# Value products of two heads in one stationary block, in two halves per batch; the sort's product on VectorE

### Which function is being tuned?

```python
scores = jnp.einsum('bqhd,bkhd->bhqk', q, k) * attn_scale[0]
scores = jnp.where(mask[None, None], -jnp.inf, scores)
attn = jax.nn.softmax(scores, axis=-1)
out = jnp.einsum('bhqk,bkhd->bqhd', attn, v).reshape(B, T, C)
return out @ Wo.T + bo
```

### Which lines change?

Two heads share one stationary block of 32 columns: the values of both (16 columns), two columns of ones, and zeros. The probabilities of both heads stream through it as 512 columns (later keys) and 256 columns (earlier keys); of the result each head uses its own 8 rows. A batch has two halves of four pairs instead of four groups of four heads, and each half fills the bank, is copied, transposed and divided by itself. The probabilities get a third buffer, the values a second one; the order on TensorE and ScalarE changes. In the sort, the product by the tile number moves from GpSimd to VectorE.

```diff
-            def weigh_values(b, g, u):
-                pe.wait_ge(pr_masked, 8 * b + 2 * g + 2)
-                if g == 0:
-                    wait(pe, pv_out, b)
...
-                            t_.matmul(dst[:, 0:SEQ], v_aug[:, 2 * u + 1, h, :], prob1[:, h % 8, :], start=(k == 0),
...
+            def weigh_values(b, half):
+                pe.wait_ge(pr_masked, 8 * b + 4 * half + 4)
+                wait(pe, pv_out, 2 * b + half)
+                dst = PV[:, :].rearrange("p (j q) -> p j q", j=2)
+                tile0 = 2 * (b % 2)
+                for keys in (1, 0):
+                    for band in range(BANDS):
+                        m = BANDS * half + band
+                        values = v_aug[:, b // 2 % 2, tile0 + keys, m, :]
+                        pair = slice(m % 2 * 2, m % 2 * 2 + 2)
+                        rows_of = slice(VCOL * band, VCOL * (band + 1))
+                        weights = probs(b, m // 2)[1 - keys][:, pair, :]
+                        ins = t_.matmul(dst[rows_of, :, 0:SEQ if keys else P], values, weights, start=(keys == 1),
+                                        stop=(keys == 0), skip_group_check=True)
...
# TensorE, one turn
-                    if has["prev"]:
-                        weigh_values(b - 1, 3, 1 - u)
                     if has["v"]:
                         project_v(n, r)
...
-                            if g == 2 and k == 0 and has["prev"]:
-                                att_transposes(b)
                             if g == 3 and k == 0 and has["prev2"]:
-                                router2(b)
+                                xn2_transposes(b)
                             if g == 3 and k == 1 and ahead:
                                 negmax_transposes(n if u == 0 else n + 1, 1 - u)
...
+                            if g == 3 and k == 1 and has["prev2"]:
+                                router2(b)
                         if g == 0:
...
-                                pv_transposes(b)
+                                pv_transposes(b, 0)
+                                weigh_values(b - 1, 1)
                         if g == 1:
-                                weigh_values(b, 0, u)
...
+                                pv_transposes(b, 1)
                         if g == 2:
-                                xn2_transposes(b)
-                                weigh_values(b, 1, u)
...
+                                att_transposes(b)
+                                weigh_values(b, 0)
-                        if g == 3:
-                                project_out(b)
-                                weigh_values(b, 2, u)
+                        if g == 3 and has["prev"]:
+                            project_out(b)
# ScalarE, one turn
-                        act.wait_ge(pv_done, 4 * b)
-                        s_.copy(pv_s[:, :, :], PV[:, :].rearrange("p (a q) -> p a q", a=2)).then_inc(pv_out, 1)
...
                         evac_xnT(n + 2, r)
+                    if has["prev"]:
+                        evac_values(b - 1, 1)
                     if has["main"]:
                         exps(b, 1, (0, 1))
...
                     if has["main"]:
-                        exps(b, 2, (1, 2))
...
+                        evac_values(b, 0)
                         exps(b, 3, (0,))
# the sort, VectorE
+                    dve.wait_ge(inv_slot, r * STEPS + step_ + 1)
+                    v_.tensor_tensor(slot_num[:, w, 1, :, :], slot_hot[:, w, :, :],
+                                     tile_no[:, INV * step_:INV * (step_ + 1)].unsqueeze(1).to_broadcast(
+                                         [P, SLOTS, INV]), ALU.mult).then_inc(inv_tile, 1)
```

More of the change, by code:

```diff
@@ L54 @@
 BANDS = P // VCOL
+DENOM = 2 * HD
+PROBS = 3
 RSQRT_GUESS = 0x5F3759DF
@@ L57 @@
 TWO_BF16_ONES = 1.0 + 127 / 2 ** 16
-X2_STEPS = 4
+X2_STEPS = 5
 def macaron(nc, x, wq, bq, wk, bk, wv, bv, wo, bo, attn_scale, macro_w, micro_w, gate_w, up_w, down_w, out,
@@ L68, in sem, with also @@
             return ctx.enter_context(nc.semaphore(name))
+        def also(name, shape, dt):
+            with nc.sbuf_tensor(name, shape, dt) as buf:
+                return buf
         bank = [ctx.enter_context(nc.psum_tensor(f"bank{i}", [P, 512], F32)) for i in range(8)]
@@ L117, in macaron @@
         pos = sb("pos", [P, NT], I32)
-        pos_i = sb("pos_i", [P, P, INV], I32)
         slot_f = sb("slot_f", [P, SLOTS])
@@ L136, in macaron @@
         slot_out = norm_space[:, 2 * C:2 * C + RING * XROW].rearrange("p (u c) -> p u c", c=XROW)
-        snT_hi = sb("snT_hi", [P, 2, P], F32R)
-        snT_lo = sb("snT_lo", [P, 2, P], F32R)
+        snT = also("snT", [P, 2, 2, P], F32R)
+        snT_hi, snT_lo = snT[:, 0, :, :], snT[:, 1, :, :]
+        prob0_third = sb("prob0_third", [P, 4, P])
         ffn_space = sb("ffn_space", [P, 6 * 512])
@@ L151, in macaron @@
         k_stack = [sb(f"k_stack{r}", [P, 2, HEADS, SEQ], BF16) for r in range(2)]
-        v_aug = sb("v_aug", [P, 4, HEADS, VCOL])
+        v_aug = sb("v_aug", [P, 2, 4, HEADS // 2, VCOL])
         maxs = sb("maxs", [P, 2, HEADS])
@@ L156, in macaron @@
         prob1 = sb("prob1", [P, 8, SEQ])
+        prob1_third = sb("prob1_third", [P, 4, SEQ])
         prob0 = sb("prob0", [P, 8, P])
         pv_s = sb("pv_s", [P, 2, SEQ])
+        pv_half = [pv_s[:, :, :], norm_space[:, 512:1024].rearrange("p (w t) -> p w t", w=2)]
         rden = sb("rden", [P, 2, HEADS])
@@ L275, in macaron @@
         slot_hot = hot_space[:, hot_at[1]:hot_at[2]].rearrange("p (w c u) -> p w c u", w=HOTS, u=INV)
+        pos_i = hot_space[:, 7168:8192].bitcast(I32).rearrange("p (c u) -> p c u", u=INV)
         onehot = pv_s[:, 0, :].rearrange("p (g t) -> p g t", g=GROUPS)
@@ L321, in use_b, with probs @@
         def use_b(b, j):
[L322 to L328, removed]
+            if b == 1:
+                return {0: 0, 1: 1, 2: 2, 5: 3}[j]
+            if b == BATCH + 1:
+                return 6 * b - 11 + j
+            return 6 * b - 8 + j
+        B_USES = use_b(BATCH + 1, 4) + 1
+        def probs(b, g):
+            slot = (4 * b + g) % PROBS
+            if slot == 2:
+                return prob1_third, prob0_third
+            return prob1[:, 4 * slot:4 * slot + 4, :], prob0[:, 4 * slot:4 * slot + 4, :]
         def stages(i, v):
@@ L418, in fill_stacks @@
                 sp.wait_ge(fill_ready, 1)
-                zeros = v_aug[64:KMAX, :, :, :].rearrange("p k h c -> p (k h c)")
+                zeros = v_aug[64:KMAX, :, :, :, :].rearrange("p r k h c -> p (r k h c)")
                 for r in range(2):
@@ L547, in fill_sources @@
                 step(g.memset(att[KMAX:KROWS, :, :, :], TWO_BF16_ONES))
-                step(g.memset(v_aug[:, :, :, :], 0.0))
+                step(g.memset(v_aug[:, :, :, :, :], 0.0))
                 pool.sem_inc(fill_ready, 1)
@@ L552, in ones_of_values @@
                 pool.wait_ge(stacks_ready, 16 * N_FILLS)
-                for g4 in range(HEADS // BANDS):
-                    k = g4 % 3
-                    step(g.memset(v_aug[:, :, BANDS * g4:BANDS * (g4 + 1), 9 * k + 8:9 * k + 9], 1.0))
+                columns = v_aug[:, :, :, :, :].rearrange("p r k h c -> p (r k h) c")
+                for j in range(2):
+                    step(g.memset(columns[:, :, DENOM + j * HD:DENOM + j * HD + 1], 1.0))
                 pool.sem_inc(ones_ready, 1)
@@ L577, in router @@
                         fill_sources(2 * i + 2)
[L579 to L590, removed]
             def ffn(r):
@@ L612, in ffn @@
                 pool.wait_ge(weights_lo, 1)
+                wait(pool, pv_done, 2 * BATCH * r)
                 step(g.memset(slot_rows[:, :, :], 0.0))
@@ L654, in mask_probs @@
                 pool.wait_ge(st_free, 12 * b + 3 * g4 + 2)
-                heads = slice(4 * (g4 % 2), 4 * (g4 % 2) + 4)
-                for k, some in ((2, prob1[:, heads, P:SEQ]), (3, prob0[:, heads, :])):
+                later, earlier = probs(b, g4)
+                for k, some in ((2, later[:, :, P:SEQ]), (3, earlier[:, :, :])):
                     pool.wait_ge(st_free, 12 * b + 3 * g4 + k)
@@ L693, in _ @@
             router()
-            sort(0)
             ffn(0)
@@ L697, in _ @@
             attention()
-            sort(1)
             ffn(1)
@@ L791, in evac_v @@
                 act.wait_ge(a_full, use_v(n) + 1)
[L792 to L797, removed]
+                wait(act, pv_done, 4 * n - 4)
+                src = BA[:, :].rearrange("p (t m c) -> p t m c", t=4, c=2 * HD)
+                s_.copy(v_aug[:, n % 2, :, :, 0:2 * HD], src).then_inc(a_free, 1)
             def evac_negmax(n, u):
@@ L817, in centre_x2 @@
             def centre_x2(b):
-                act.wait_ge(x2_step, X2_STEPS * (b - 1) + 3)
+                act.wait_ge(x2_step, X2_STEPS * (b - 1) + 4)
                 if b >= 2:
-                    act.wait_ge(b_full, use_b(b, 2) + 1)
+                    act.wait_ge(b_full, use_b(b, 3) + 1)
                 for k in range(2):
@@ L846, in exps @@
```

(113 more changed lines are left out.)

### What does the profiler show before the change?

How to read it: one execution, slowest core, us unless ns; L and a number is a source line. 1 busy time by engine, 2 the same in 40 slices (tenths; PEclk the granted TensorE clock), 3 DMA queues, 4 the chain that set the end, 5 groups by cost and what they waited for, 6 DMA issues and landing times.

```text
span 1104.8 us, 25756 instructions
## 1 busy us (share of the span) xinstructions
PE 913.9 (83%) x7798; PEld 682.6 (62%) x7798; DVE 783.8 (71%) x3866; ACT 549.2 (50%) x1342; POOL 597.4 (54%) x742
## 2 busy tenths in 40 slices
PE   7736999999935888888888888888884389999996
PEld 7724888888713555565555555656552268888885
DVE  5595666666656788887888888888874855556553
ACT  5432334333312667776677666776663323334332
POOL 4045666666432556665655556656331566667662
PEclk9999999999955999999999999999996589999998
DMA  9074111111085334444343333444300611111110
GB/s 279 1 157 106 44 43 47 45 44 44 28 206 136 104 99 104 117 110 109 104 106 98 105 91 100 115 117 103 103 3 1 157 43 43 43 40 48 43 42 18
DMA packets 77867, 92.40 MB, mean 84 GB/s; under 512 B 9284, under 2 KB 68364, under 8 KB 72488
## 3 DMA queue, kind: packets, MB, share of 16 engines
q1 hardware_dynamic: 69160, 73.62, 25.7%
q0 software_dynamic: 8576, 17.13, 5.7%
HBM read 58.74 MB, written 30.08 MB: 80 GB/s over the span
## 4 chain that ended last, share of the span: by engine, by line
PE 54%; DVE 23%; ACT 10%; DMA 6%; issue 5%; POOL 1%; SPq 1%; POOLq 0%; ACTq 0%; DVEq 0%
PE bank L1416 11%; DVE bank L1183 10%; PE bank L1370 6%; PE bank L1372 6%; PE bank L1371 5%; PE bank L1381 5%; ACT prob L857 4%; DMA q_stack<-negmaxT 4%; PE bank L1440 3%; DVE k_stack L1064 3%; DVE maxs L1183 2%; PE bank L1502 2%; PE bank L1321 2%; PE bank L1486 2%; PE bank L1445 2%
## 5 line engine op out<-in xcount | busy, mean ns | idle before, releaser
L1183 DVE CUSTOM_DVE_ANT_0 bank<-bank,mask_qk 128x256 f32<-128x256 f32 (+1 forms) x1024 | 330.8, 388 | 81.0 <-PE bank L1465 76.0
L658 POOL TENSOR_SCALAR_AFFINE_SELECT prob<-prob 128x512 f32<-128x512 f32 x256 | 158.4, 635 | 201.5 <-ACT prob L857 201.3
L857 ACT ACTIVATE prob<-bank 128x512 f32<-128x512 f32 x384 | 219.2, 606 | 39.9 <-PE bank L1481 25.9
L1149 DVE SCALAR_TENSOR_TENSOR ffn_space<-ffn_space,prob,bank 128x256 f32<-128x256 f32 x268 | 116.9, 477 | 143.9 <-ACT ffn_space L766 140.9
L762 ACT COPY ffn_space<-bank 128x256 f32<-128x256 f32 x268 | 86.7, 376 | 247.4 <-PE bank L1381 247.4
L600 POOL DMA_INDIRECT prob<-token_rows,ids x134 | 137.9, 1029 | 47.4 <-issue 43.7
L1416 PE MATMUL bank<-down_s,ffn_space 128*128 x1072 | 151.5, 284 | 1.3 <-ACT ffn_space L762 1.3
L1416 PEld LDWEIGHTS bank<-down_s,ffn_space 128*128 128x128 f32 x1072 | 129.9, 191 | 24.3 <-issue 22.5
L1183 DVE DVE_READ_ACCUMULATOR2_ANT maxs<- 128x1 f32 x1024 | 142.1, 139 | 0.0
L1481 PE MATMUL bank<-q_stack,k_stack 98*128 98x256 bf16 x512 | 98.5, 274 | 11.8 <-DMA q_stack<-negmaxT 11.4
L1465 PE MATMUL bank<-k_stack,q_stack 96*128 96x256 bf16 x512 | 95.9, 280 | 11.8 <-DMA k_stack<-qk_parts 9.2
(11 more groups left out here) (179 smaller groups left out, 1831.5 us busy)
## 6 DMA issues: line engine op xcount, KB each, us to landing
q_stack<-qk_parts SPq DMA_DIRECT2D x32, 576.0 KB
k_stack<-qk_parts SPq DMA_DIRECT2D x96, 192.0 KB
qk_parts<-ffn_space SPq DMA_DIRECT2D x64, 192.0 KB, 2.3
token_rows<-rows SPq DMA_DIRECT2D x16, 528.0 KB, 8.5
rows<-x SPq DMA_DIRECT2D x8, 520.0 KB, 7.2
rows<-in_x SPq DMA_DIRECT2D x8, 512.0 KB, 7.2
prob<-token_rows,ids POOLq DMA_INDIRECT x134, 2.6
x<-norm_space,ids POOLq DMA_INDIRECT x67, 2.3
```

The costliest lines, as they stand in the source:

```text
L658: g.affine_select(out=some, in_=some, compare_op=ALU.is_ge, fill=0.0, base=0, pattern=[[0, 4], [1, P]], channel_multiplier=-1).then_inc(pr ...
L857: s_.activation(dst, src[:, :], ACT.Exp).then_inc(st_free, 1)
L1149: ins = v_.scalar_tensor_tensor(hid[:, w, h], silu[:, w, h], slot_rows[:, u, W0 + e:W0 + e + 1], UP[w][:, h], ALU.mult, ALU.mult)
L1183: ins = v_.tensor_tensor_reduce(src[:, j * keys:(j + 1) * keys], src[:, j * keys:(j + 1) * keys], mask_qk[:, 0:keys], 1.0, LEAST, ALU.add, ...
```

### What were the times without the change?

| what | value |
|---|---|
| median of 3 runs | 1110.02 us (1108.95 to 1111.51) |
| the profiled execution | 1106.53 us, span 1104.8 us |
| busy over the span | TensorE 913.9 us (83%), VectorE 783.8 us (71%), GpSimd 597.4 us (54%), ScalarE 549.2 us (50%) |
| 600 to 700 us, inside attention (100 us) | TensorE 86.82, VectorE 84.64, ScalarE 70.31, GpSimd 58.80 us, granted clock 1.00 |
| second sort's one-hot comparisons in the chain | 15.34 us, 32 instructions |

### What happened to the run time?

Change in run time: +4.4%.

The changed kernel takes 1158.83 us (median of 4 runs, 1154.61 to 1162.35) against 1109.67 us: the ratio is 1.0435, 95% interval 1.040 to 1.047, so 49.2 us slower. The profiled executions have spans of 1159.0 and 1104.8 us.

A forecast was written before the change was run, and what follows sets the result against it. It took TensorE's and ScalarE's work ahead of the maxima's hand-over by DMA in the attention loop as the bound. From 1109.67 us, +19 us (32 x 0.6) in attention and about -3 us in the sorts gave 1126 us, range 1095 to 1160.

The forecast's parts named there:

- Slower, because value products move ahead of the hand-over: Attention loop: both halves' value products run before the negated maxima's DMA, two of four groups ran behind; slower by over 0.2%: 0.63.
- only the moved work costs, since work during the DMA is nearly free: Attention loop: TensorE and ScalarE work ahead of the maxima's DMA costs time; work during it, 0.80 us idle, nearly none.
- +1.1 us of moved work: TensorE ahead of the maxima's DMA, per batch: +1.04 us value products, +0.61 us transposes, -0.51 us router's product moved behind.
- 0.6 us a turn on average: Attention loop: average cost per batch, as TensorE's slack in every second batch takes up part; 32 x 0.6 = +19 us.
- 1.38 us for a half: TensorE's value products in attention: one half estimated at 0.92 + 0.46 us, so 2.76 us a batch against 3.44 us.
- -3 us in the sorts: Two sorts: GpSimd's 746 ns product goes, VectorE gets one more product per step but runs alone; about -3 us in all.
- The other side, stalls that take in the moved work: Attention: third probability buffer and fewer, longer products end TensorE's stalls; with sorts about 1095 us; faster by over 0.2%: 0.31.

### Why was the prediction wrong in size?

The main cause of the outcome is that the change emptied the time in which TensorE waits for the DMA of the negated maxima, and that TensorE then ran part of each pair of batches at half clock. With products that nobody reads put into that time, and nothing else changed, the kernel went from 1158.83 to 1125.67 us: 33.2 of the 49.2 us, or 30.7 us when each time is taken against the kernel before as measured beside it (1109.67 and 1107.19 us).

- *Slower, because value products move ahead of the hand-over.* Right. The attention stretch, from the first to the last issue of that DMA, grew by 57.4 us; with one half's products put back behind the hand-over the kernel took 39.4 us less, part of it through the clock.
- *The step that failed: only the moved work costs, since work during the DMA is nearly free.* The prediction saw 0.80 us of idle time at that place, moved work out of it, and put the longer idle time at nothing: its sum had no term for the clock, and every TensorE duration in it came from rows at 1.00. The idle time became 1.74 us in the mean, in every turn. Of the 455 us from 345 to 800 us, 78 us then ran at half clock, 69 us more than before; at most half of these is lost, 35 us, which agrees with the 33.2 us that came back when the idle time was filled.
- *+1.1 us of moved work, 0.6 us a turn on average, with the sorts 16 us in all.* Too small for attention, and near in the total partly by luck. With the idle time filled the kernel stood 18.5 us above the one before, sorts included. But the attention stretch alone was then 26.1 us longer (499.7 against 473.6 us), 0.84 us a turn, where the sum had 19 us; the sorts gave back more than it had. The working mixed two measures: 0.40 us for four products of 128 columns is their busy time, and from their start to the next instruction it was 0.33 us (603.48 to 603.81), so a group took 0.79 and not 0.86 us. With starts throughout, the working gives +1.35 us instead of +1.1 us (2 x 1.43 - 2 x 0.79, +0.44 for transposes, -0.37 for the router's product).
- *What the 18.5 us are.* With the idle time filled, cutting the second half's products short took 16.0 us off, cutting ScalarE's second copy short only 2.4 us: mostly TensorE's work ahead of the hand-over, as the prediction had it.
- *1.38 us for a half.* Measured 1.43 us at full clock, but 2.72 us where the clock was down.
- *-3 us in the sorts.* Right in sign, and too small: from the first to the last start of the 268-element comparison each sort went from 14.3 to 11.3 us, about 6 us in the two; beside GpSimd's product that comparison took 697 ns in the first sort, and 284 ns without.
- *The other side, stalls that take in the moved work.* It did not come: TensorE's waits for the exponentials stayed at 28.4 us (19.5 + 8.9), against 24.6 us before.

On the clock, the Trainium skill (TensorE: Matmul & The Clock Gate, in the section on what is actually happening, Part 1) says that a block sets the share of clock pulses by how busy TensorE has been recently. The trace agrees: the clock fell behind idle times such as 2.27 us, and it stood between 0.97 and 1.00 when products were put into them, which left waits of 1.0 us in the mean (25.0 us in 25 times).

### What carries over to other kernels?

Here, work that filled a wait on the critical loop was free twice: it cost no time there, and with it the granted clock stayed near 1.00, where without it 78 of 455 us ran at half clock. Before moving such work, work out the idle time that is left behind and add a term for half clock, or put something else there. And a loop with a hand-over through a DMA is read by two lists, the work ahead of it and the work behind it, not by an engine's total.

### What was not expected of the hardware?

- Adding products that nobody reads made the kernel 2.9% faster (1158.83 to 1125.67 us), with the granted clock in attention back from between 0.89 and 0.95 to between 0.97 and 1.00.
- VectorE's comparison of 268 bfloat16 elements took 722 ns in the median beside GpSimd's product and 298 ns at the least, and 284 ns in the mean once GpSimd no longer worked on it. The Trainium skill (SBUF — State Buffer, in the section on the two separate sides) calls the port pair of VectorE and GpSimd an exclusive lock that is held for a whole instruction. The trace agrees as far as it goes: 722 ns is near GpSimd's 746 ns.
